# Score rows of a graph attention layer turned on TensorE, and the order of four groups of loads changed

## The edit

Scores: TensorE transposes the four source scores of a tile (`turn_scores`, between the matmuls of the tile two later), ScalarE copies the result to SBUF (`copy_scores`), and SyncE stores four rows of 125 elements. The transposes write to places of the PSUM tile `flat`, so `turn_flat` waits for the copy. The wait of VectorE for the stores of xp moves from its first memset of the attention stage to its first `finish`. Order: the first two `load_ends` go ahead of `store_eye(1)`, and the parts of the identity are 3, 5, 5, 4, 4, 4 blocks (5, 4, 4, 4, 4, 4 before); the first counts and the early score rows are loaded inside the last turn of the loop; at a change of head pair, the counts of the visit two after it are loaded ahead of the new columns of both heads.

```diff
-EYE_PARTS = [5, 4, 4, 4, 4, 4]
+EYE_PARTS = [3, 5, 5, 4, 4, 4]
...
+        rows_sb = sb("rows", [HEADS, 3, P], F32)
...
+        def score_place(t):
+            return t % 2 if t >= NB - 2 else KC - 1
...
                 def store_scores(t):
-                    sp.wait_ge(scored, t + 1)
-                    with nc.allow_non_contiguous_dma(reason="a column becomes a row"):
-                        sp.dma_start(score_rows[:, t * P:(t + 1) * P].rearrange("h p -> p h"), sc[:, t, 0:HEADS]
-                                     ).then_inc(sc_out[0 if t < EARLY_ROWS else 1], 16)
+                    sp.wait_ge(scores_copied, t + 1)
+                    sp.dma_start(score_rows[:, t * P:(t + 1) * P], rows_sb[:, t % 3, :]).then_inc(sc_out[t % 3], 16)
+
+                def scores_stored(eng, n):
+                    for b in range(3):
+                        reach(eng, sc_out[b], 16 * len(range(b, n, 3)))
...
                 sp.dma_start(low_b[:, :, :], lows[:, 0:EG].partition_broadcast(NB)).then_inc(low_in, 16)
-                store_eye(1)
                 sp.wait_ge(w_lo_made, KC)
                 sp.wait_ge(ends_stored, 64)
                 load_ends(0)
                 load_ends(1)
+                store_eye(1)
...
                     if t >= 1:
                         store_xp(t - 1)
-                        store_scores(t - 1)
+                    if t >= 3:
+                        store_scores(t - 3)
+                    if t == NB - 1:
+                        load_counts(0)
+                        scores_stored(sp, EARLY_ROWS)
+                        for j in range(2):
+                            load_row(0, j, 0, EARLY_ROWS * P)
...
-                load_counts(0)
-                sp.wait_ge(sc_out[0], 16 * EARLY_ROWS)
-                for j in range(2):
-                    load_row(0, j, 0, EARLY_ROWS * P)
+                store_scores(NB - 3)
+                store_xp(NB - 1)
+                store_scores(NB - 2)
                 store_scores(NB - 1)
-                store_xp(NB - 1)
-                sp.wait_ge(sc_out[1], 16 * (NB - EARLY_ROWS))
+                scores_stored(sp, NB)
                 for j in range(2):
                     load_row(0, j, EARLY_ROWS * P, NODES)
...
                     if v > 0 and RUN_FIRST[r] == v:
                         load_xp(r, 1)
-                    if v + 2 < NV:
+                    if v + 2 < NV and v not in RUN_FIRST[1:]:
                         load_counts(v + 2)
...
                     if v + 1 in RUN_FIRST[1:]:
+                        if v + 3 < NV:
+                            load_counts(v + 3)
                         load_xp(RUN_OF[v + 1], 0)
...
+                def copy_scores(t):
+                    act.wait_ge(scores_turned, t + 1)
+                    reach(act, sc_out[t % 3], 16 * (t // 3))
+                    place = score_place(t)
+                    nc.scalar.activation(rows_sb[:, t % 3, :], flat[0:HEADS, place, 0:P], ACT.Copy).then_inc(scores_copied, 1)
...
                     if t + 3 < NB:
                         deviation(t + 3)
+                    if t >= 2:
+                        copy_scores(t - 2)
                     evict(t)
+                for t in (NB - 2, NB - 1):
+                    copy_scores(t)
...
                     if u == 0:
                         dve.wait_ge(bias_in, ROWS_SEM)
+                        for b in range(2):
+                            dve.wait_ge(xp_out[b], 2 * ROWS_SEM * len(range(b, NB, 2)))
...
                 dve.wait_ge(scored, NB)
-                for b in range(2):
-                    dve.wait_ge(xp_out[b], 2 * ROWS_SEM * len(range(b, NB, 2)))
...
                 def turn_flat(t):
                     pe.wait_ge(prepared, t + 1)
                     reach(pe, x_lo_made, t)
+                    reach(pe, scores_copied, t - 3)
...
+                def turn_scores(t):
+                    pe.wait_ge(scored, t + 1)
+                    pe.wait_ge(x_lo_made, min(t + 4, NB))
+                    reach(pe, scores_copied, t)
+                    nc.tensor.transpose(flat[0:HEADS, score_place(t), 0:P], sc[:, t, 0:HEADS], ident[0:P, 0:P]
+                                        ).then_inc(scores_turned, 1)
...
                                 number += 1
+                                if number == 30 and t >= 2:
+                                    turn_scores(t - 2)
...
+                for t in (NB - 2, NB - 1):
+                    turn_scores(t)
+                pe.wait_ge(scores_copied, NB)
                 pe.wait_ge(compared, WINDOWS)
                 pe.wait_ge(ones_set, 2)
```

More of the change, by code:

```diff
@@ L749, in gat @@
         scored = own("scored")
-        sc_out = [own("sc_out0"), own("sc_out1")]
+        scores_turned = own("scores_turned")
+        scores_copied = own("scores_copied")
+        sc_out = [own(f"sc_out{b}") for b in range(3)]
         rows_in = [own("rows_in0"), own("rows_in1")]
@@ L868, in _ @@
-                store_eye(1)
[L869 to L889, removed]
-                        store_scores(t - 1)
-                    if t + 2 < TILES_E:
-                        load_ends(t + 2)
+                    sp.wait_ge(scores_copied, t + 1)
@@ L934, in store_x1 @@
                     rows_dma(sp, x1[1 + b * P:1 + (b + 1) * P, g * GW:(g + 1) * GW], x1_sb[:, v % 2, :], x1_out[v % 2])
-                load_counts(0)
-                sp.wait_ge(sc_out[0], 16 * EARLY_ROWS)
-                for j in range(2):
-                    load_row(0, j, 0, EARLY_ROWS * P)
+                load_x(0)
+                edges(src_i, src)
+                edges(dst_i, dst)
+                for c in range(KC):
+                    load_w(c)
+                    if c in (1, 3):
+                        load_x((c + 1) // 2)
@@ new lines, in _ @@
+                sp.wait_ge(ends_made, 4)
+                store_ends(0, dst_r)
+                store_ends(1, src_r)
+                sp.wait_ge(low_made, 2)
+                with nc.allow_non_contiguous_dma(reason="a column becomes a row"):
+                    sp.dma_start(lows.rearrange("e (c r) -> r e c", c=4), low[:, :, :]).then_inc(low_stored, 16)
+                sp.wait_ge(eye_set, 2)
+                store_eye(0)
+                sp.wait_ge(low_stored, 16)
+                sp.dma_start(low_b[:, :, :], lows[:, 0:EG].partition_broadcast(NB)).then_inc(low_in, 16)
@@ new lines, in _ @@
+                sp.wait_ge(w_lo_made, KC)
+                sp.wait_ge(ends_stored, 64)
+                load_ends(0)
+                load_ends(1)
+                store_eye(1)
+                sp.wait_ge(keys_made, 4)
+                for i, att in enumerate((att_src, att_dst)):
+                    rows_dma(sp, att_sb[:, i, :], att.rearrange("h c -> (h c)").partition_broadcast(P), att_in)
+                load_x(3)
+                store_eye(2)
+                sp.dma_start(x1[0:1, :], eye[0:1, 2:2 + 2 * D].bitcast(F32)).then_inc(zero_out, 16)
@@ new lines, in _ @@
+                for t in range(NB):
+                    if t + 4 < NB:
+                        load_x(t + 4)
+                    if t in EYE_AT:
+                        store_eye(3 + EYE_AT.index(t))
+                    if t == 2:
+                        sp.wait_ge(most_cast, 1)
+                        with nc.allow_non_contiguous_dma(reason="a column becomes a row"):
+                            sp.dma_start(needed[0:1, :], most_i[:, :]).then_inc(needed_in, 16)
+                    if t >= 1:
+                        store_xp(t - 1)
+                    if t >= 3:
[5 more added lines that the diff above has]
+                            load_row(0, j, 0, EARLY_ROWS * P)
+                    if t + 2 < TILES_E:
+                        load_ends(t + 2)
```

## The program it belongs to

```python
x = x + gat(layernorm(x), edges)          # 3125 nodes x 1024, 53125 edges, 4 heads of 256
x = x + channel_mix(layernorm(x))
x = x + gcn(layernorm(x), edges)
x = x + layernorm(x) @ W[chosen] + b[chosen]

def gat(x, edges):
    xp = (x @ W).reshape(N, 4, 256)
    a_src, a_dst = einsum('nhc,hc->nh', xp, att_src), einsum('nhc,hc->nh', xp, att_dst)
    e = leaky_relu(a_src[src] + a_dst[dst], 0.2)
    alpha = segment_softmax(e, dst)
    return relu(segment_sum(xp[src] * alpha, dst) + bias)
```

## The kernel as it stood

| | before |
|---|---|
| time, median of 3 runs | 4221.48 us (4209.48 to 4226.61) |
| profiled execution: time, span | 4193.82 us, 4192.1 us |
| busy: PE, DVE, ACT, POOL | 93%, 61%, 33%, 29% |
| PE in 850 to 900 us (a full stretch) | 279 matmuls, granted clock 1.00 |
| PE in 650 to 700 and 700 to 750 us (visits 7 and on) | 274 and 216 matmuls, clock 1.00 and 0.90 |
| PE in 1800 to 1900 us (visit 48) | 556 matmuls |
| DVE before the mask at 707.39 us | idle 14.67 us, ended by DMA gat_cnt<-counts |
| PE's next product, at 714.18 us | idle 8.14 us; the one at 704.50 idle 0.98 us, ended by DMA gat_xp<-xp |
| SyncE issues: eye part 0, low_b, eye part 1, ends | 25.50, 38.11, 38.41, 40.45 us |
| granted clock 60 to 80, 80 to 90, 90 to 100 us | 0.50, 0.87, 1.00 |
| moved by DMA, 0 to 50 and 50 to 100 us | 242 and 275 GB/s |
| DVE in 150 to 400 us | 245.94 of 250 us busy |
| SyncE issues the last score store, the last xp store, the remaining score rows | 444.67, 452.99, 464.27 us |

### Its profile

One profiled execution on the slowest core, in us unless ns is written; L12 is line 12 of the kernel. 1 busy time (PEld: TensorE's weight loads), 2 busy tenths in 40 slices (PEclk: granted clock), 3 DMA queues, 4 the chain that ended last, 5 costly groups with the idle time before them and its releaser, 6 DMA issues. The chain is left out here.

```text
span 4192.1 us, 50977 instructions
## 1 busy us (share of the span) xinstructions
PE 3880.7 (93%) x18567; PEld 3195.5 (76%) x18567; DVE 2558.8 (61%) x3687; ACT 1385.6 (33%) x1419; POOL 1232.2 (29%) x539
## 2 busy tenths in 40 slices
PE   5999599999999999994999999999996997997999
PEld 3666488888888888884888888888884775785787
DVE  6999698898998978884664442333443333332554
ACT  1111365666666666662222211110002222222100
POOL 0466697997898971000000000000000000000000
PEclk7999799999999999997999999999997998998999
DMA  8666636227236465553665544664225667664222
GB/s 250 102 72 61 116 66 124 45 47 142 50 70 111 80 119 126 125 126 112 196 190 152 157 138 130 192 184 133 88 81 119 111 112 135 112 112 111 84 88 69
DMA packets 526977, 486.40 MB, mean 116 GB/s; under 512 B 373634, under 2 KB 423936, under 8 KB 524766
## 3 DMA queue, kind: packets, MB, share of 16 engines
q1 hardware_dynamic: 349966, 482.53, 47.3%
q0 software_dynamic: 176800, 1.07, 4.8%
HBM read 334.41 MB, written 135.33 MB: 112 GB/s over the span
## 5 line engine op out<-in xcount | busy, mean ns | idle before, releaser
L1397 POOL DMA_INDIRECT counts<-gat_add,gat_cell x425 | 1176.2, 2768 | 416.5 <-issue 260.1
L1474 PE MATMUL gat_acc<-gat_xp,gat_flipped 125*125 125x257 f32 x5000 | 1232.5, 384 | 3.7 <-DMA gat_xp<-xp 3.1
L1474 PEld LDWEIGHTS gat_acc<-gat_xp,gat_flipped 125*125 125x125 f32 x5000 | 887.1, 190 | 108.6 <-issue 2.5
L1959 PE MATMUL chain_acc<-chain_w_hi,chain_x_hi 128*125 128x512 f32 x1600 | 643.0, 402 | 16.1 <-DVE chain_w_lo L1835 16.1
L1959 PE MATMUL chain_acc<-chain_w_lo,chain_x_hi 128*125 128x512 f32 x1600 | 633.6, 396 | 0.0
L1959 PE MATMUL chain_acc<-chain_w_hi,chain_x_lo 128*125 128x512 f32 x1600 | 632.2, 395 | 0.0
L1024 ACT ACTIVATE gat_flipped<-gat_turned 125x375 f32<-125x375 f32 (+1 forms) x800 | 372.2, 493 | 516.9 <-PE gat_turned L1462 516.7
L1462 PEld LDWEIGHTS gat_turned<-ident,gat_wt 125*125 125x125 f32 x2500 | 401.7, 191 | 141.6 <-DVE gat_wt L1309 50.2
L1840 DVE TENSOR_TENSOR chain_x_lo<-chain_flat,chain_x_hi 128x1000 fp32r<-128x1000 f32 x100 | 120.0, 1200 | 624.0 <-ACT chain_x_hi L1745 624.0
L1462 PE MATMUL gat_turned<-ident,gat_wt 125*125 125x125 f32 x2500 | 407.9, 275 | 89.8 <-DVE gat_wt L1309 89.8
L1302 DVE SCALAR_TENSOR_TENSOR gat_wt<-gat_wt 125x3125 f32<-125x3125 f32 x100 | 341.5, 3415 | 77.7 <-ACT gat_wt L1012 75.8
(11 more groups left out here) (172 smaller groups left out, 4390.0 us busy)
## 6 DMA issues: line engine op xcount, KB each, us to landing
gat_cnt<-counts SPq DMA_DIRECT2D x50, 683.6 KB
prop_cnt<-counts SPq DMA_DIRECT2D x50, 683.6 KB
chain_xc<-x SPq DMA_DIRECT2D x50, 448.0 KB
gat_xp<-xp SPq DMA_DIRECT2D x15, 1456.0 KB
gat_xp<-xp SPq DMA_DIRECT2D x15, 1344.0 KB
gat_srow<-score_rows SPq DMA_DIRECT2D x14, 1367.2 KB
counts<-gat_eye SPq DMA_DIRECT2D x5, 2735.2 KB
gat_x<-in_x SPq DMA_DIRECT2D x25, 448.0 KB
```

What stands on the lines that cost most here:

```text
L1397: nc.gpsimd.indirect_dma_start(counts, bass.IndirectOffsetOnAxis(cell[:, q:q + 1], 0), add[:, q:q + 1], None, compute_op=ALU.add).then_inc ...
L1474: last = nc.tensor.matmul(acc[0:P, j, 0:C + 1], flipped[:, c % BUFS, b - START[c], :], xps[j][:, b, :], start=(b == 0), stop=(b == NB - 1))
L1959: last = nc.tensor.matmul(acc[0:P, b, span], left[:, b, c, :], right[:, p % 2, c, span], start=(c == 0 and m == 0), stop=(c == KC - 1 and ...
```

## On the chip

Faster: a run takes 2.6% less time than it did.

The changed kernel took 4109.66 us (median of four runs, 4106.30 to 4113.83), the kernel before 4224.05 us beside it (4209.48 to 4226.93): ratio 0.9736, 95% interval 0.9712 to 0.9761, so 114 us or 2.6% faster. The forecast was 4161 us with a range of 4135 to 4190; the direction was right, the size was not. In a later comparison, on another occasion, the changed kernel took 4107.61 us beside 4202.40 us (ratio 0.9776, interval 0.9760 to 0.9793), 95 us. The two traces lie 84.6 us apart (4192.1 and 4107.5 us), which is less than either, because the traced run of the kernel before took 4193.82 us, less than any timed run of the first comparison.

A forecast was written before the change was run, and what follows sets the result against it. TensorE was taken to pace the attention stage and VectorE most of the projection, with the change acting where both wait for transfers. Gains of 40, 10 and 9 us, about 60 us in sum, led to 4161 us, range 4135 to 4190.

The forecast's parts named there:

- Changes of head pair: Attention stage: with counts ahead of columns, TensorE's 45.1 us of waits go; columns land about 4 us later; gain 40 us.
- Score rows: End of the projection: rows of 500 bytes instead of single elements, and the moved wait for xp stores, gain 10 us.
- Start: First tiles: ends behind three identity blocks come about 18 us sooner, but VectorE halts for x; gain 9 us.
- The way to slower: Projection: TensorE's turning of x waits for ScalarE's copy, 3 us in each of 25 tiles, giving 4236 us; slower: 0.02.

## Afterwards

### Why the prediction was wrong

**Changes of head pair: the cause was right, the size was not.** The forecast said that TensorE loses some 65 us at six changes, because VectorE waits for counts that stand in the queue behind 6.25 MB of columns, and that the new order would win 40 us, since the columns would then land about 4 us later and keep 4 of 11 us at each change as lost. That step failed: the columns did not come later. With the new order alone the kernel before ran 60.8 us faster (4133.8 against 4194.6 us on one chip, 58.9 us against the six runs of it that agree), and with this order alone undone the changed kernel ran 54 to 56 us slower. **This is the main cause of the measured outcome.** The six waits of 45.1 us, and the lower clock behind each, were gone; the waits for columns came to 2.4 us in one trace of the changed kernel and 0.7 us in another (3.1 us before), and to 7.3 us with the new order alone. Of those 7.3 us, 4.0 us lie at the fifth change, which GpSimd's scatter of the edges still overlapped in that kernel; in the changed kernel it was over by then, and there is no wait. The loss of 4 us at each change is the counts' bytes over the rate, as if the queue were full when they are issued. It was not: the new columns may only be loaded once the old ones are used, and until then the queue has room. At the first change the counts were issued at 641.19 us and the columns at 645.82 us, and the queue had moved 2 GB/s in the ten us from 630 to 640 us; at the other five changes the counts were 2.9 to 4.7 us ahead of the columns, in a queue that had moved 1 to 13 GB/s. The product that had to wait for the first change's columns started 36.0 us after they were issued with the new order and 36.1 us after with the old one. What came back, 54 to 61 us, is near the 65 us that the forecast named before it took off its loss, although one reading was off: the 100 us around the first change hold 68 matmuls too few (490 against 558), not 65.

**Score rows: half was missing.** The forecast gave 10 us, for rows in place of single elements and for the later wait for the stores of xp, all of it at the end of the projection. The gap there did shrink by 11.4 us, and rows did it: with the single elements put back, and that wait left late, the gap was 45.1 us again (45.3 us before). But that kernel was 22 to 24 us slower than the changed one. This term was the second that failed, at half its size, since such a store also holds up others. GpSimd's scatter of the edges waited 72.0 us for its transfers in 275 us of the projection before the change and 76.0 us with the single elements put back, and 5.2 us with rows (86, 86 and 119 scatters in that time). With the elements put back its last part was issued at 1649 us rather than 1469 us; 3.1 us of waits for columns came at the change of head pair that it still overlapped. The first five tiles took 6 to 11 us longer with them, and 6 to 9 us of that were left at the end of the projection; by which way is not shown. These stores were 12500 of 526977 packets and 50 KB in all; the forecast judged them by their place on the path, not by what shared the DMA engines with them. The Trainium skill, on the page "DMA: Bandwidth & Descriptors", section "Rules for kernel authors", says that a strided last dimension becomes one descriptor for each element; the packets of this case agree: 12424 fewer, where 25 stores of 500 elements became 25 of four rows, which makes 12400.

**Start: about right.** The forecast was that the first ends come about 18 us sooner, that VectorE then halts for x, and that 9 us remain. (Its own figures, six blocks of 782 KB at 242 GB/s, make 19 us.) The first wait for ends fell by 14.6 us, a second one of 6.9 us followed it, VectorE waited 9.5 us for x, and the projection ended 9.8 us sooner; with the old order put back alone the kernel was 5 to 8 us slower.

**The way to slower did not occur.** It was that TensorE's turning of x would wait for ScalarE's copy behind the deviation of a later tile, 3 us in each of 25 tiles. Tiles took 15.0 to 15.7 us in the middle of the projection in both kernels, TensorE never waited for such a copy there, and the one new wait was of 4.0 us, for the last tile's scores.

**The kernel before was not at one level.** The forecast measured from 4221 us with terms from a trace of 4192 us. The parts undone (counts behind the columns, single-element stores, ends behind the identity) cost, added up, between 81 and 88 us (54 to 56, 22 to 24, 5 to 8), which fits the 84.6 us between the traces and the 84.9 us between its 4194.6 us on one occasion and the changed kernel's 4109.7 us on another. The first comparison had it at 4224 us. So of the 54 us by which the forecast gain of 60 us fell short of 114 us, the changes of head pair hold 14 to 21 us, the score rows 12 to 14 us, and some 30 us are the level of the kernel before in that comparison. One source of its spread is shown: a late scatter that made a seventh wait, 6 us of the attention stage in a trace of 4196.6 us. Whether several such waits make up the whole way to 4224 us is open, as no trace of so slow a run was taken. That the changed kernel, whose scatter waits 5.2 us where that of the kernel before waits 72.0 us, spreads over 8 us at most in each comparison is in line with it.

### What to carry to other kernels

When a transfer is moved ahead of another, ask first what the queue does at that moment: where the later one still waits for a buffer and the queue is idle, the earlier one costs it little (here 0.8 MB issued 2.9 to 4.7 us ahead of 6.25 MB did not make them late). Judge a store of single elements not by the path that it lies on but by everything that shares its DMA engines, scatters above all. And where a kernel's timed runs lie well above its traced one, look for a wait that is near to occurring, such as a load held by work that is only just in time.

### What the runs showed of the hardware

In 275 us of the projection, some 18 stores of 500 single elements (2 KB each) raised the busy share of the DMA engines from 0.41 to 0.63 at about the same 67 GB/s, and cut the indirect DMAs that GpSimd got through from 119 to 86. The time that SyncE is held at an issue varies from run to run while the first tiles load: the same two loads took it 12.05 and 2.58 us behind a store of single elements in two kernels, and 3.20 and 5.56 us without one in two traces of a third.
